# Half chunks, a seventh buffer and other orders at the start of a graph kernel

### What does this kernel compute?

```python
# x: 8192 x 128, adj: 8192 x 8192, both float32
h = jnp.maximum((x - mean(x)) / jnp.sqrt(var(x) + 1e-5), 0.0)   # by row
msg = jnp.matmul(adj.T, h)
inv_deg = 1.0 / adj.sum(axis=0)
inv_deg = jnp.where(jnp.isinf(inv_deg), 0.0, inv_deg)
out = x + msg * inv_deg[:, None]
```

### Which lines change?

Tile 6 of group 0 lands in a buffer of its own, made of the space of split_sums and deg_seen, and the tiles behind it shift by one among the six buffers. The head and the first two chunks of x are loaded (the head) and normalised (chunks 0 and 1) in halves. ScalarE copies the degrees of tile 0. Chunk 2's squares and the sums and squares of chunk 3 move to other places, with the last squares of chunk 3 behind tile 16. TensorE starts the whole blocks of chunk 2's tiles when they land and no longer when they are rounded.

```diff
-    x_parts = [0, HEAD] + [HEAD + RAW * n for n in (1, 2, 3, 4, 5, 6, 8, ITERS)]
-    stretches = [(2, 3), (3, 4), (4, 6), (6, ITERS - 2)]
+    x_parts = [0, HALF, HEAD] + [HEAD + RAW * n for n in (1, 2, 3, 4, 5, 6, 8, ITERS)]
+    stretches = [(3, 4), (4, 6), (6, ITERS - 2)]
...
-        split_sums = sb("split_sums", [P, MAX_COLS])
+        scratch = sb("scratch", [P, GROUP_COLS])
+        split_sums = scratch[:, 0:MAX_COLS]
+        deg_seen = scratch[:, MAX_COLS:GROUP_COLS].rearrange("p (j c) -> p j c", c=P)
...
+        def is_extra(g, i, k):
+            return g == 0 and isinstance(i, int) and tile_of(i, k) == EXTRA
+        def ahead_of_extra(g, i, k):
+            return g == 0 and (i is None or isinstance(i, int) and tile_of(i, k) < EXTRA)
+        def raw_slot(g, i, k):
+            return slot(g, i, k, RAW) if ahead_of_extra(g, i, k) else (slot(g, i, k, RAW) - 1) % RAW
+        def raw_tile(g, i, k, c0, c1):
+            return scratch[:, c0:c1] if is_extra(g, i, k) else adj_raw[:, raw_slot(g, i, k), c0:c1]
+        def wait_landed(eng, g, i, k):
+            if is_extra(g, i, k):
+                eng.wait_ge(extra_landed, 16)
+            elif ahead_of_extra(g, i, k):
+                eng.wait_ge(adj_landed[raw_slot(g, i, k)], 16)
+            else:
+                loads = ((g * TILES + k - 1) // RAW + 1 if i is None
+                         else (g * TILES + HEAD + k - 1) // RAW + i + 1)
+                eng.wait_ge(adj_landed[raw_slot(g, i, k)], 16 * loads)
...
+        def wait_half(eng, first_ready, ready, c, n):
+            if n == 0:
+                eng.wait_ge(first_ready, c + 1)
+            else:
+                eng.wait_ge(ready[0], c + 1 + ready[1])
+        var_chunks, rstd_chunks, shift_chunks = (var_ready, 0), (rstd_ready, 0), (shift_ready, 0)
+        relu_chunks, rounded_chunks, h_chunks = (relu_ready, 1), (rounded_ready, 1), (h_ready, 1)
+        def half_places(n):
+            return slice(n * RAW // 2, (n + 1) * RAW // 2)
...
+                    if not ahead_of_extra(g, i, k) and not is_extra(g, i, k):
+                        first_round = g == 0 and isinstance(i, int) and tile_of(i, k) <= EXTRA + RAW
+                        back = RAW + 1 if first_round else RAW
+                        wait_back(sp, multiplied, g, i, k, back)
+                        wait_back(sp, deg_added, g, i, k, back)
+                        wait_back(sp, pool_added, g, i, k, back)
                     load_adj(g, i, k)
...
             load_x(0)
             reload(0, None, 0, 1)
             load_x(1)
-            reload(0, None, 1, HEAD)
+            reload(0, None, 1, 2)
             load_x(2)
+            reload(0, None, 2, HEAD)
             reload(0, 0, 0, 2)
             load_x(3)
-            reload(0, 0, 2, RAW)
+            reload(0, 0, 2, 3)
             load_x(4)
-            reload(0, 1, 0, 4)
+            reload(0, 0, 3, RAW)
+            reload(0, 1, 0, 1)
             load_x(5)
-            reload(0, 1, 4, RAW)
+            reload(0, 1, 1, 3)
+            load_x(6)
+            reload(0, 1, 3, RAW)
             reload(0, 2, 0, 1)
-            load_x(6)
+            load_x(7)
             reload(0, 2, 1, RAW)
             for n, (i0, i1) in enumerate(x_stretches):
-                load_x(7 + n)
+                load_x(8 + n)
...
+            def half_scale(c, n):
+                places = half_places(n)
+                wait_half(pool, half_var_ready, var_chunks, c, n)
+                if c == 0:
+                    pool.wait_ge(relu_ready, 1)
+                else:
+                    wait_half(pool, half_relu_ready, relu_chunks, c - 1, n)
+                nc.gpsimd.tensor_tensor(rstd[:, places], var_eps[:, places], minus_half[:, places],
+                                        ALU.pow).then_inc(rstd_ready if n else half_rstd_ready, 1)
+                wait_half(pool, half_rstd_ready, rstd_chunks, c, n)
+                t0 = chunk_tiles(c)[0]
+                nc.gpsimd.tensor_tensor(shift[:, places], neg_mean[:, t0 + places.start:t0 + places.stop],
+                                        rstd[:, places],
+                                        ALU.mult).then_inc(shift_ready if n else half_shift_ready, 1)
...
+            def round_half(c, n):
+                t0, places = chunk_tiles(c)[0], half_places(n)
+                wait_half(act, half_relu_ready, relu_chunks, c, n)
+                nc.scalar.activation(h_rounded[:, places, :],
+                                     h_all[:, t0 + places.start:t0 + places.stop, 0:D],
+                                     ACT.Copy).then_inc(rounded_ready if n else half_rounded_ready, 1)
+            def normalise_half(c, n):
+                wait_half(act, half_shift_ready, shift_chunks, c, n)
+                normalise(c, half_places(n).start, half_places(n).stop)
+            def round_and_fix_half(c, k):
+                round_adj(0, c, k)
+                if k % (RAW // 2) == 0:
+                    wait_half(act, half_h_ready, h_chunks, c, k // (RAW // 2))
+                fix_h(0, c, k)
             def iteration_0():
                 for k in range(RAW):
-                    round_adj(0, 0, k)
-                    if k == 0:
-                        wait_chunk(act, h_ready, 0)
-                    fix_h(0, 0, k)
+                    round_and_fix_half(0, k)
                     if k == 1:
-                        act.wait_ge(x_landed[3], 16)
+                        normalise_half(0, 1)
+                        round_half(0, 1)
+                    if k == 2:
+                        act.wait_ge(x_landed[4], 16)
                         sum_rows(2, 0, RAW // 2)
+                    if k == 3:
+                        sum_rows(2, RAW // 2, RAW)
+                    if k == 4:
+                        normalise_half(1, 0)
+                        round_half(1, 0)
+                    if k == 5:
+                        normalise_half(1, 1)
+                        round_half(1, 1)
+            def iteration_1():
+                for k in range(RAW):
+                    round_and_fix_half(1, k)
+                    if k < 2:
+                        sum_squares(2, 3 * k, 3 * k + 3)
                     if k == 2:
-                        wait_scale(act, shift_ready, 1)
-                        normalise(1, 0, RAW // 2)
-                    if k == 3:
-                        normalise(1, RAW // 2, RAW)
-                    if k == 4:
-                        wait_chunk(act, relu_ready, 1)
-                        round_h(1)
-                        sum_rows(2, RAW // 2, RAW)
-                    if k == 5:
-                        sum_squares(2, 0, RAW)
-            def iteration_1():
-                for k in range(RAW):
-                    round_adj(0, 1, k)
-                    if k == 0:
-                        wait_chunk(act, h_ready, 1)
-                    fix_h(0, 1, k)
-                    if k == 0:
-                        act.wait_ge(x_landed[4], 16)
-                    if k < 2:
-                        sum_rows(3, 3 * k, 3 * k + 3)
+                        act.wait_ge(x_landed[5], 16)
+                        sum_rows(3, 0, RAW)
                     if k == 3:
                         wait_scale(act, shift_ready, 2)
                         normalise(2, 0, RAW // 2)
...
                         normalise(2, RAW // 2, RAW)
                         wait_chunk(act, relu_ready, 2)
                         round_h(2)
+                    if k == 5:
+                        sum_squares(3, 0, RAW // 2)
+            def iteration_2():
+                for k in range(RAW):
+                    round_and_fix(0, 2, k)
+                    if k == 0:
+                        sum_squares(3, RAW // 2, RAW)
+                    if k == 1:
+                        act.wait_ge(x_landed[6], 16)
+                    if k in (1, 2):
+                        sum_rows(4, 3 * k - 3, 3 * k)
+                    if k == 3:
+                        wait_scale(act, shift_ready, 3)
+                        normalise(3)
+                    if k == 4:
+                        wait_chunk(act, relu_ready, 3)
+                        round_h(3)
                     if k >= 4:
-                        sum_squares(3, 3 * k - 12, 3 * k - 9)
+                        sum_squares(4, 3 * k - 12, 3 * k - 9)
             act.wait_ge(head_relu_ready, 1)
             nc.scalar.activation(h_fixed[:, 0:HALF, 0, :], h_all[:, 0:HALF, 0:D],
                                  ACT.Copy).then_inc(head_hi_ready, 1)
             round_adj(0, None, 0)
+            nc.scalar.activation(degree_sums(0), raw_tile(0, None, 0, pool_cols(0), split_cols(0)),
+                                 ACT.Copy).then_inc(deg_added, 1)
+            round_adj(0, None, 1)
             act.wait_ge(relu_ready, 1)
             nc.scalar.activation(h_rounded[:, 0:HALF, :], h_all[:, HALF:HEAD, 0:D],
                                  ACT.Copy).then_inc(rounded_ready, 1)
-            round_adj(0, None, 1)
```

(181 more changed lines are left out.)

### What does the profiler show before the change?

One profiled execution on the slowest core, in us unless ns is written; L12 is line 12 of the kernel. 1 busy time (PEld: TensorE's weight loads), 2 busy tenths in 40 slices (PEclk: granted clock), 3 DMA queues, 4 the chain that ended last, 5 costly groups with the idle time before them and its releaser, 6 DMA issues.

```text
span 791.0 us, 14672 instructions
## 1 busy us (share of the span) xinstructions
PE 782.8 (99%) x4728; PEld 690.2 (87%) x4728; DVE 761.1 (96%) x671; ACT 525.2 (66%) x866; POOL 557.1 (70%) x285
## 2 busy tenths in 40 slices
PE   8999999999999999999999999999999999999998
PEld 7898999999888888888888888888888888888886
DVE  6989998888999999999999999999999999999998
ACT  4888998886766566566576656656667655665562
POOL 4333343322386889999959669999996768999994
PEclk9999999999999999999999999999999999999999
DMA  9999999999999999999999999999999999999991
GB/s 352 384 385 361 420 395 346 338 340 346 328 348 339 350 376 359 369 361 361 360 341 341 341 330 417 367 353 355 354 360 335 340 344 348 397 368 360 352 348 53
DMA packets 53586, 277.28 MB, mean 351 GB/s; under 512 B 4400, under 2 KB 20784, under 8 KB 20784
## 3 DMA queue, kind: packets, MB, share of 16 engines
q1 hardware_dynamic: 53552, 276.84, 95.4%
HBM read 272.63 MB, written 4.19 MB: 350 GB/s over the span
## 4 chain that ended last, share of the span: by engine, by line
PE 85%; DVE 6%; issue 3%; DMA 3%; ACT 2%; POOL 0%; SPq 0%; DVEq 0%; ACTq 0%; POOLq 0%
PE sums L859 56%; PE sums L835 28%; DVE sums L636 3%; DMA adj_raw<-in_adj_dram 3%; DVE adj_lo L618 2%; ACT adj_hi L388 1%; DVE x_sb L660 1%; PE sums L901 1%; ACT h_all L361 1%; PE sums L916 0%; POOL rstd L305 0%; DVE stats L579 0%; ACT h_all L373 0%; POOL shift L308 0%; ACT h_fixed L393 0%
## 5 line engine op out<-in xcount | busy, mean ns | idle before, releaser
L298 POOL TENSOR_TENSOR deg_pool<-deg_pool,adj_raw 128x512 f32<-128x512 f32 (+1 forms) x252 | 531.2, 2108 | 206.3 <-DVE adj_lo L618 119.6
L388 ACT ACTIVATE adj_hi<-adj_raw 128x1536 fp32r<-128x1536 f32 (+1 forms) x256 | 366.7, 1432 | 243.9 <-PE sums L859 226.0
L618 DVE TENSOR_TENSOR adj_lo<-adj_raw,adj_hi 128x1536 fp32r<-128x1536 f32 (+1 forms) x256 | 437.9, 1711 | 21.8 <-ACT adj_hi L388 19.5
L859 PE MATMUL sums<-adj_hi,h_fixed 128*128 128x512 f32 (+1 forms) x1536 | 411.3, 401 | 0.6 <-ACT h_fixed L393 0.5
L835 PEld LDWEIGHTS sums<-h_all,adj_raw 128*128 128x128 f32 x2304 | 292.0, 191 | 20.7 <-issue 2.3
L859 PEld LDWEIGHTS sums<-adj_hi,h_fixed 128*128 128x128 f32 x1536 | 265.5, 189 | 43.5 <-issue 0.6
L636 DVE TENSOR_TENSOR sums<-adj_raw,sums 128x1024 f32<-128x1024 f32 x248 | 302.6, 1220 | 0.1
L835 PE MATMUL sums<-h_all,adj_raw 128*128 (+1 forms) x2304 | 298.6, 275 | 1.8 <-DMA adj_raw<-in_adj_dram 1.2
L859 PE MATMUL sums<-adj_lo,h_fixed 128*128 128x512 f32 (+1 forms) x768 | 211.8, 382 | 0.2 <-DVE adj_lo L618 0.2
L859 PEld LDWEIGHTS sums<-adj_lo,h_fixed 128*128 128x128 f32 x768 | 139.8, 188 | 29.8 <-DVE adj_lo L618 1.3
L393 ACT ACTIVATE h_fixed<-h_all 128x256 fp32r (+1 forms) x254 | 101.9, 401 | 0.1
(11 more groups left out here) (47 smaller groups left out, 103.2 us busy)
## 6 DMA issues: line engine op xcount, KB each, us to landing
adj_raw<-in_adj_dram SPq DMA_DIRECT2D x256, 1024.0 KB, 5.0
out_dram<-x_sb SPq DMA_DIRECT2D x3, 1024.0 KB, 8.6
x_sb<-in_x_dram SPq DMA_DIRECT2D x6, 384.0 KB, 7.9
x_sb<-in_x_dram SPq DMA_DIRECT2D x2, 768.0 KB, 9.0
out_dram<-x_sb SPq DMA_DIRECT2D x6, 128.0 KB, 1.9
x_sb<-in_x_dram SPq DMA_DIRECT2D x1, 256.0 KB, 2.8
out_dram<-x_sb SPq DMA_DIRECT2D x1, 256.0 KB, 2.4
```

What stands on the lines that cost most here:

```text
L298: nc.gpsimd.tensor_tensor(part, part, adj_cols, ALU.add).then_inc(pool_added, 1)
L388: nc.scalar.activation(adj_hi[:, s, 0:split_cols(g)], adj_raw[:, slot(g, i, k, RAW), 0:split_cols(g)], ACT.Copy).then_inc(hi_ready, 1)
L618: nc.vector.tensor_tensor(adj_lo[:, s, 0:cols], adj_raw[:, raw, 0:cols], adj_hi[:, s, 0:cols].bitcast(F32), ALU.subtract).then_inc(lo_read ...
L859: mm = nc.tensor.matmul(sums[:, SPLIT_BANK0 + b, 0:w], weights, moving[:, s, c:c + w], start=first and p == 0, stop=last and p == 2, skip_ ...
```

### What were the times without the change?

| what | value |
|---|---|
| median of three runs | 791.61 us (790.51 to 793.85) |
| the profiled execution | 792.74 us, its span 791.0 us |
| TensorE busy | 782.8 us, 99% of the span |
| VectorE, ScalarE, GpSimd busy | 761.1, 525.2, 557.1 us |
| transfers | 277.28 MB, mean 351 GB/s, hardware queue at 95.4% of 16 engines |
| TensorE idle before tile 0 for the landing of adj | 1.2 us |

### What was expected?

The prediction took TensorE to bound the kernel, with 3.08 us to be won in the opening. Its gains of 1.1, 0.9 and 0.3 us summed to 2.3 us, for a forecast of 789.3 us, range 787.7 to 791.2.

### Faster or slower?

About level: a run takes 0.19% more time than it did.

The changed kernel took 792.75 us (median of 22 runs, 792.36 to 794.01), the kernel before 791.49 us beside it (22 runs); the ratio is 1.0019, 95% interval 1.0013 to 1.0025. It became slower by 1.26 us, where 2.3 us of gain had been forecast. The profiled execution of after took 793.63 us, its span is 791.4 us.

The account below looks back on a forecast made before the run.

Parts of the forecast that it names:

- TensorE sets the end: Whole span: TensorE is busy for 99% of it, so only the opening's loss against its 3.09 us pace can be won.
- The gain of 1.1 us at tile 15: Group 0, tile 15: its 1.12 us over TensorE's pace, laid to ScalarE's late rounding of tiles 15 and 16, would go.
- The gain of 0.9 us: Opening, tiles 0 to 4: half chunks bring h sooner, winning about half of the 1.96 us lost against TensorE's pace.
- The gain of 0.3 us by the halved first load of x: Before tile 0: 128 KB less to load, about 0.37 us, of which perhaps 0.3 us shows.
- stalls by late roundings and late buffers at six of tiles 4 to 16: Other side: doubled small operations on GpSimd and VectorE stall six of these tiles by 0.5 us each, for 792.3 us.

### Why was the prediction wrong?

The main cause of the slowdown is the place of one GpSimd operation. The change puts the inverse root and the shift of chunk 2 behind the degree sum of tile 12, two tiles later than before. ScalarE waits 1.31 us for that shift, its rounding of tile 16 starts at 58.30 us where it starts at 57.03 us with the shift put back, and TensorE then takes 3.72 us over tile 16 and 3.57 us over tile 18, where its pace is 3.09 us. With that alone put back, the changed kernel took 791.16 us in place of 792.75; with GpSimd's new order alone done to the kernel before, it took 792.33 us in place of 791.28. Of this last 1.05 us, 0.8 us lie in the span and 0.26 us outside. So the place costs 0.8 us in one kernel and 1.6 us in the other, and the rest of the change is worth nothing that can be measured (ratio 1.0005, interval 0.9996 to 1.0014). This is the step that failed first of all: the forecast was the sum of three gains, 1.1, 0.9 and 0.3 us, and it held no term for the order on GpSimd.

- That TensorE sets the end was right. What it loses in the opening stays lost: in all eight profiled executions the span ends 711.9 to 712.1 us after the start of tile 22. In the profiles before and after, the change was ahead by 2.24 us at the start of tile 16 and behind by 0.33 us at the start of tile 22, and the span became 0.4 us longer.
- The gain of 1.1 us at tile 15, which took 1.12 us more than TensorE's pace of 3.09 us, was too large. It was read from one profiled execution of before, of 792.74 us, which is 1.25 us above the median of 791.49. Three other profiled executions had the same order in this stretch: of 791.09 us (eight unused semaphores), 790.82 us (x moved behind tile 24) and 790.82 us (TensorE's chunk 2 written out). Tile 15 took 3.09, 3.38 and 3.53 us in them, so in executions near the median 0 to 0.44 us were to be won.
- The gain of 0.9 us, half of what tiles 0 to 4 lost, came true as far as it goes: they take 16.49 us after and 17.41 us before, 0.92 us less. But tiles 7 and 8 then take 3.31 and 3.44 us, 0.57 us over two paces, which takes more than half of it back. The two other kernels with the change lose 0.86 and 1.45 us from tile 5 to tile 9. In these three, tile 9 starts at 36.52 to 36.70 us, though tile 0 started at 6.63 to 7.71 us; in five profiles with the old order it starts at 36.34 to 37.64 us. On average 0.3 us of the gain is left there.
- The gain of 0.3 us by the halved first load of x was not seen. Tile 0 started at 6.63, 7.11 and 7.71 us in three executions with the halved load and at 6.70, 6.95, 7.44, 7.51 and 7.88 us in five without it; the scatter is larger than the term. Nor would an earlier start have lasted, as the starts of tile 9 show.
- On the other side the prediction looked at the number of small operations on GpSimd and VectorE and forecast stalls by late roundings and late buffers at six of tiles 4 to 16. Part of it came, at tiles 7 and 8. For the rest the mechanism was close, a wait on GpSimd's order that delays ScalarE's roundings, but not the operation: the one that hurt most was neither halved nor doubled, only moved. The Trainium skill (Perfetto Trace Analysis, Tensor Engine Instruction) calls GpSimd, VectorE and ScalarE strict first-in, first-out engines. The trace agrees: the variance was ready at 43.92 us, and the root began at 47.63 us, behind two degree sums that wait for VectorE.
- A term outside the span was missing from the sum. Time less span is 1.78 us for the kernel before (1.73 to 1.83 in 58 runs) and 2.22 us for the changed one (median of 22), 0.44 us more. With the shift put back, the median span is 788.9 us against 789.3 us before, 0.4 us shorter, and this fixed cost takes just that away.

So the account is about 1.6 us for the late shift and 0.4 us outside the span, less 0.4 us won by the rest: 1.6 us. That is the distance between a kernel with the whole change and a transfer of x moved, 792.76 us, and the kernel before beside it, 791.11 us. The first comparison gave 1.26 us, because the kernel before stood at 791.49 us there; the 0.4 us between these medians is scatter.

That the late shift delays TensorE is shown by both directions of the edit. The loss at tiles 7 and 8 is read from a profile alone. In the one with the shift put back, tile 8's rounded part was there at 33.32 us, and VectorE began its split at 34.32 us, behind the moments of half a chunk and a degree sum. No run moved these.

### What carries over to other kernels?

When an order is rewritten, list for every operation that another engine waits for what now stands ahead of it on its own engine, and when its input is ready; a root of 1.3 us placed two sums too late cost 0.8 us in one kernel and 1.6 us in the other, more than the rest won. Before a gap of one microsecond in a profile is put into a sum, compare the profiled execution's own time with the median: an execution 1.25 us above it can show gaps that the median does not have. Time won ahead of a wait that another engine sets is handed back there: in the changed kernels tile 9 started no sooner for an earlier tile 0. Compare time less span as well, since a change can add to it what no row shows.

### What was not expected of the hardware?

Time less span is nearly constant for one program and depends on the program: 1.78 us for the kernel before, 2.04 us with eight more instructions written out for GpSimd alone (a chunk's six sums, the root and the shift; 1.99 to 2.08 in 11 runs), and 2.22 to 2.26 us for the three kernels with the change, whose GpSimd program has twelve more (those eight, and four for the roots and shifts in halves). It did not move with eight more semaphores (1.79 us), with TensorE's chunk written out (1.785 us), or with the transfers of x rearranged (1.80 us). What in the longer GpSimd program costs this, and what the change's other engines add, stays open.
